# Earlier layer-norm statistics and filler products at the start of attention

## The diff under test

`statistics` is split off from `normalize` on VectorE. For batch 0 it still stands right ahead of `normalize`; for batches 1, 2 and 3 it stands in steps -5, -4 and -3. `normalize` keeps GpSimd's part, which still waits for the count of finished variances. Fillers, unread products of constants into a bank of the key buffers, come into TensorE's order: 14 in step -5, four each in steps -4 and -3, four after each of the six scores in step -2, and four after five of the six in step -1; 80 instead of 70 stand ahead of the list.

```diff
         project = [("project", (v - 7) // PER_BATCH)] if v >= 7 and v % PER_BATCH == 3 and v < UNITS else []
         b = (v - FIRST + 1) // PER_BATCH
         normal = [("normalize", b)] if (v - FIRST + 1) % PER_BATCH == 0 and 0 < b < BATCH else []
-        if v < -1:
-            return work + sum(S, []) + normal
+        busy = [("spin", v, n) for n in range(6)]
+        if v < -2:
+            return work + [("statistics", v - FIRST + 1)] + busy[0:1]
+        if v == -2:
+            return work + [item for n in range(6) for item in S[n] + busy[n:n + 1]] + normal
+        if v == -1:
+            return [S[0][0], S[1][0], busy[1], S[2][0], busy[2], S[3][0], busy[3]] + turns + [S[4][0], busy[4], S[5][0], busy[5]] + work
         return (N[0] + S[0] + S[1] + N[1] + S[2] + N[2] + S[3] + N[3] + normal + turns + N[4] + S[4] + project +
                 outputs + S[5] + work + N[5])
...
-    PLAN = [("normalize", 0)]
+    PLAN = [("statistics", 0), ("normalize", 0)]
     for v in range(FIRST, UNITS):
         PLAN += step_plan(v)
...
-            def normalize(b):
+            def statistics(b):
                 tiles = slice(QT * b, QT * (b + 1))
                 v_.wait_ge(x_loaded[b], 16)
                 for t in range(QT * b, QT * (b + 1)):
...
                 v_.tensor_scalar_add(variance[:, tiles], moments[:, tiles, 1], EPS).then_inc(variance_ready, 1)
+
+            def normalize(b):
                 if b == 0:
+                    tiles = slice(0, QT)
                     r, s = inverse[:, tiles], scratch[:, tiles]
...
+            def filler(v, n):
+                spin(pe, const, ps_keys[:, 0, :], 14 if v == FIRST else 4)
+
             pe.wait_ge(const.ready, 1)
-            spin(pe, const, ps_keys[:, 0, :], 70)
+            spin(pe, const, ps_keys[:, 0, :], 80)
```

More of the change, by code:

```diff
@@ L1149, in _ @@
                 what, of = item[0], item[1:]
-                if what in ("normalize", "rows", "stacks", "scores", "turns", "outputs", "project"):
-                    {"normalize": normalize, "rows": rows, "stacks": stacks, "scores": scores, "turns": turns,
+                if what in ("statistics", "normalize", "rows", "stacks", "scores", "turns", "outputs", "project"):
+                    {"statistics": statistics, "normalize": normalize, "rows": rows, "stacks": stacks, "scores": scores, "turns": turns,
                      "outputs": outputs, "project": project}[what](*of)
@@ L1297, in project @@
                 last.then_inc(front_made, 1)
+            def filler(v, n):
+                spin(pe, const, ps_keys[:, 0, :], 14 if v == FIRST else 4)
             pe.wait_ge(const.ready, 1)
-            spin(pe, const, ps_keys[:, 0, :], 70)
+            spin(pe, const, ps_keys[:, 0, :], 80)
             for item in PLAN:
                 what, of = item[0], item[1:]
-                if what != "normalize":
+                if what not in ("statistics", "normalize"):
                     {"rows": rows, "stacks": stacks, "values_in": values_in, "scores": scores, "turns": turns,
-                     "keys": keys, "outputs": outputs, "project": project}[what](*of)
+                     "keys": keys, "outputs": outputs, "project": project, "spin": filler}[what](*of)
 def macaron_kernel(nc, hidden, w_qkv, w_o, Wg, w1, w2, out):
```

## The computation

```python
def _layernorm(x, axis=-1, eps=1e-05):
    m = jnp.mean(x, axis=axis, keepdims=True)
    v = jnp.var(x, axis=axis, keepdims=True)
    return (x - m) / jnp.sqrt(v + eps)

def _L0_attn_ref(hidden_states, w_qkv, w_o):
    ...
    qkv = jnp.einsum('bsh,oh->bso', hidden_states, w_qkv)
    qkv = qkv.reshape(B, S, 3, num_heads, head_dim)
    ...
    scores = jnp.einsum('bhqd,bhkd->bhqk', q, k) * scale
    scores = jnp.where(causal, scores, jnp.finfo(scores.dtype).min)
    probs = jax.nn.softmax(scores, axis=-1)
    attn = jnp.einsum('bhqk,bhkd->bhqd', probs, v)
    ...
    return jnp.einsum('bsh,oh->bso', attn, w_o)

x = x + 0.5 * _L0_ffn_ref(_layernorm(x), Wg, w1, w2)
x = x + _L0_attn_ref(_layernorm(x), w_qkv, w_o)
x = x + 0.5 * _L0_ffn_ref(_layernorm(x), Wg, w1, w2)
```

## Where the time went without the edit

| | |
|---|---|
| time, median of 3 | 839.33 us (833.71 to 839.9) |
| the profiled execution's own time | 837.06 us |
| its span | 835.3 us |
| TensorE busy | 766.1 us, 92% of the span |
| VectorE busy | 443.1 us, 53% |
| ScalarE busy | 366.2 us, 44% |
| GpSimd busy | 310.9 us, 37% |
| mean granted TensorE clock | 0.966 |

### Its profile

One profiled execution on the slowest core, in us unless ns is written; L12 is line 12 of the kernel. 1 busy time (PEld: TensorE's weight loads), 2 busy tenths in 40 slices (PEclk: granted clock), 3 DMA queues, 4 the chain that ended last, 5 costly groups with the idle time before them and its releaser, 6 DMA issues. The chain is left out here.

```text
span 835.3 us, 15880 instructions
## 1 busy us (share of the span) xinstructions
PE 766.1 (92%) x6126; PEld 670.3 (80%) x6126; DVE 443.1 (53%) x848; ACT 366.2 (44%) x611; POOL 310.9 (37%) x363
## 2 busy tenths in 40 slices
PE   5789999999999987898998998886899999999997
PEld 3469999999999965565665664645799999999997
DVE  7766345544634225777677674259446345444530
ACT  3215445534534301456546556231246345544631
POOL 3154554463434252232132122102734544464133
PEclk9999999999999997799999999897999999999999
DMA  9424543354242144012222110070542652454122
GB/s 330 127 71 135 155 130 86 101 149 121 51 121 26 15 113 152 36 47 79 78 80 105 57 51 3 26 228 3 185 110 64 159 127 62 129 138 108 38 25 25
DMA packets 60070, 80.27 MB, mean 96 GB/s; under 512 B 11140, under 2 KB 46980, under 8 KB 59988
## 3 DMA queue, kind: packets, MB, share of 16 engines
q1 hardware_dynamic: 44660, 60.35, 21.6%
q0 software_dynamic: 15360, 19.23, 12.6%
HBM read 51.72 MB, written 19.01 MB: 85 GB/s over the span
## 5 line engine op out<-in xcount | busy, mean ns | idle before, releaser
L610 DVE SCALAR_TENSOR_TENSOR second_h_lo<-second_ps_h,second_h_hi 128x320 fp32r<-128x320 f32 x128 | 62.9, 492 | 104.5 <-ACT second_h_hi L469 104.5
L610 DVE SCALAR_TENSOR_TENSOR first_h_lo<-first_ps_h,first_h_hi 128x320 fp32r<-128x320 f32 x128 | 62.9, 492 | 104.5 <-ACT first_h_hi L469 104.5
L386 POOL DMA_INDIRECT after_first<-first_scaled,first_add_now x40 | 69.6, 1740 | 115.2 <-ACT first_scaled L462 112.0
L386 POOL DMA_INDIRECT out_dram<-second_scaled,second_add_now x40 | 69.2, 1729 | 115.5 <-ACT second_scaled L462 112.9
L1104 DVE TENSOR_REDUCE at_maxima<-at_ps_front 128x4 f32<-128x512 f32 (+2 forms) x96 | 96.8, 1039 | 20.9 <-PE at_ps_front L1232 20.7
L986 POOL TENSOR_SCALAR_AFFINE_SELECT at_probs<-at_probs 128x512 f32<-128x512 f32 x64 | 39.9, 635 | 142.4 <-ACT at_probs L1044 142.4
L721 PE MATMUL second_ps_o<-second_w_hi,second_h_hi 128*128 128x256 f32 x320 | 91.2, 285 | 0.0
L721 PE MATMUL first_ps_o<-first_w_hi,first_h_hi 128*128 128x256 f32 x320 | 91.1, 285 | 0.0
L721 PE MATMUL second_ps_o<-second_w_lo,second_h_hi 128*128 128x256 f32 x320 | 90.0, 281 | 0.0
L721 PE MATMUL second_ps_o<-second_w_hi,second_h_lo 128*128 128x256 f32 x320 | 90.0, 281 | 0.0
L721 PE MATMUL first_ps_o<-first_w_hi,first_h_lo 128*128 128x256 f32 x320 | 89.9, 281 | 0.0
(11 more groups left out here) (271 smaller groups left out, 1751.8 us busy)
## 6 DMA issues: line engine op xcount, KB each, us to landing
first_w_raw<-in_L_ffn_w_dram SPq DMA_DIRECT2D x16, 1024.0 KB, 8.7
second_w_raw<-in_L_ffn_w_dram SPq DMA_DIRECT2D x16, 1024.0 KB, 6.6
at_q_stack<-at_pre_hi SPq DMA_DIRECT2D x16, 256.0 KB, 2.5
at_k_stack<-at_pre_hi SPq DMA_DIRECT2D x16, 256.0 KB, 2.5
x<-_attn_hidden_states_dram SPq DMA_DIRECT2D x4, 512.0 KB, 6.0
normed_rows<-first_xn SPq DMA_DIRECT2D x4, 512.0 KB, 7.0
x<-after_first SPq DMA_DIRECT2D x4, 512.0 KB, 6.1
at_q_stack<-at_pre_lo SPq DMA_DIRECT2D x8, 256.0 KB, 2.8
```

Of the source, the lines that this page charges most:

```text
L386: pool.indirect_dma_start(sum_rows, bass.IndirectOffsetOnAxis(ap=add_now[par][:, s:s + 1], axis=0), scaled[par][:, s, :], None, bounds_che ...
L610: v.scalar_tensor_tensor(h_lo[:, f, a * HALF:(a + 1) * HALF], ps_h[:, f % 2, a, 0:HALF], 0.0, h_hi[:, f, a * HALF:(a + 1) * HALF].bitcast( ...
```

## On the chip

New time over old: 0.995, so faster.

The kernel after the change takes 833.23 us (median of 20 runs, 829.19 to 834.64). Twenty runs of the kernel before, among them the three of the table ahead, have a median of 837.34 us (833.71 to 839.9). The ratio is 0.995, with a 95% interval of 0.9938 to 0.9963: 4.1 us faster. The profiled execution has a span of 831.8 us, against 835.3 before.

The account below looks back on a forecast made before the run. At attention's start (310 to 345 us) VectorE or the stacks' transfers were taken to bound, not TensorE. Gains of 2.0, 1.9, 1.5 and nearly 0 sum to 5.4 us: 839.3 to 833.9 us, 828.5 to 838.8 in 8 of 10.

Parts of the forecast that it names:

- Stack products at full clock: At attention's start, first stack products run at full instead of lower clock: 2.5 us, of which 2.0 counted.
- Free there: Statistics moved into steps where VectorE waits 3.65 and 4.44 us were said to cost nothing there.
- they hide: Four unread products, 0.46 us, take less than one reduction of about 1 us, so hide while the clock holds.
- Statistics off the reductions: Batch 1's statistics leave their place between two units' maxima on VectorE: 1.9 us won.
- Full clock among the scores: Full clock between 330 and 345 us, where VectorE takes over as the limit: 1.5 us won.
- The statistics of batches 2 and 3: They leave steps in which TensorE is over 90% busy: gain nearly 0.
- The way to slower: Clock falls among sparse 64-row score products despite fillers; groups cost about 0.9 us in ten places: about 842 us.
- the gain passes whole to the end: All 5.4 us should reach the end, since the second feed-forward starts only after attention's last rows.
- The sum of 5.4 us: Total at attention's start: stack products 2.0, statistics 1.9, full clock 1.5, batches 2 and 3 nearly 0.

## Looking back

### Why the predicted 833.9 us came near, and which of its terms were wrong

The main cause of the 4.1 us lies between two units' score maxima. From the end of unit 0's maxima to the end of unit 1's the kernel before takes 9.71 us, in both of its traces, and the kernel after 7.15: 2.56 us won. With only the statistics moved it takes 8.29, with the clock still at 0.50 there: 1.42 us are the statistics, and the other 1.14 are the fillers that keep the clock at 1.00. VectorE's waits for scores in this stretch went from 1.39 us before to 1.87 with the statistics moved and to 0.82 after the whole change. From unit 1 to unit 3 another 0.6 to 1.1 us follow (21.92 and 21.41 us in the two traces of before, 20.79 after); they go with the fillers, since the three kernels with fillers among the scores took 20.76 to 20.79 there and the two with the statistics moved but no such fillers 21.57 and 21.70.

Neither part does it alone. By the end of unit 1's maxima, counted from attention's first statistics, the kernel before stood at 33.98 us in the trace whose clock did not fall ahead of the first scores (36.55 in the other), the statistics alone at 34.01, the fillers alone at 35.70 and the whole change at 32.33. The fillers alone, with the statistics in place, lengthened the stretch from unit 0 to unit 1 to 10.20 us, and the kernel took 834.74 us against 836.97, a ratio of 0.9983 whose interval reaches 1.0003; the statistics alone gave 835.3 us, ratio 0.9973 (0.9957 to 0.9988). The two are not ranked: their intervals overlap. That of the statistics alone also touches that of the whole change (0.9938 to 0.9963), so the division into parts rests on the traces, one of each kernel and two of the kernel before, and not on the times.

- **Stack products at full clock, counted as 2.0 us: the size failed.** The term was the query and key products of the first batch at the full clock, and it took the lower clock ahead of them as certain. It is not: in one trace of the unchanged kernel 310 to 320 us ran at 0.66 and the first scores came 18.98 us after attention's first statistics; in another the same stretch ran at 1.00 and they came at 16.34. After the change they come at 17.24. So the early part wins 1.74 us against one execution and loses 0.90 against the other. At the lower clock three products of 512 columns in a row take 1.28 us from start to start (312.99 to 314.27 before), 0.427 us each. The Trainium skill, page "TensorE: Matmul & The Clock Gate", section "Wait — 56ns, not 53.3ns?", gives 426.7 ns from start to start for 512 columns at 1.2 GHz; the trace agrees. The section "What's actually happening" of the same page in the Trainium skill says of the slow products at a kernel's start that their number varies from run to run of one kernel; the two traces show the like for a fall in the middle, 0.66 against 1.00.
- **"Free there", of the statistics, and "they hide", of four fillers: both failed ahead of the scores.** The prediction put the statistics at nothing in the early steps, where VectorE waits, and each group of four fillers at nothing beside a reduction. With the statistics alone at full clock the first scores stood at 17.02 us, 0.68 later than the 16.34 of the trace without an early fall; with the fillers alone at 17.28, 0.94 later, about the two groups of four ahead of the scores at 0.46 each. Together they cost 0.90. The 14 fillers did hide: the stack products begin 7.76 to 7.77 us after the first statistics in every trace.
- **Statistics off the reductions, 1.9 us: right place, 1.42 measured.** At half clock 0.48 us of the room turns into longer waits of VectorE for scores (1.87 us in the stretch instead of 1.39).
- **Full clock among the scores, 1.5 us: right place, 2.05 measured.** With the statistics moved and the early fillers kept, leaving out the fillers among the scores put the end of unit 3's maxima 2.21 us later than after the whole change; 0.16 of it was there by unit 0, and 2.05 came behind it.
- **The statistics of batches 2 and 3, nearly 0: held.** The maxima of units 3, 4 and 8 end 4.76, 4.76 and 4.80 us earlier by the timeline (at 362.68, 374.94 and 423.46 us before); batch 2's statistics stood ahead of unit 4's last maxima and batch 3's ahead of unit 8's.
- **The way to slower, a clock that falls in spite of the fillers, some 7 us for ten groups:** it did not come, 1.00 from 310 to 350 us. (The plan has eleven groups among the scores, and ten at 0.9 us would be 9.) It did come in part with the fillers alone, where the statistics leave TensorE idle for 1.67 us, and a group of four then took 1.04 us.
- **That the gain passes whole to the end: not in the profiled execution.** The first expert of the second feed-forward took 15.88 us instead of 14.35, at clocks of 0.75 and 0.91 over 590 to 595 and 595 to 600 us. The kernel with the statistics alone, without a filler, took 15.89 there, and the three kernels with all the fillers alone, or the moved statistics and part of the fillers, 14.35, so the fall does not go with the fillers; what brings it is not shown.

The sum of 5.4 us was therefore that of one execution (5.35 by unit 3, against 2.27 for the trace without an early fall) and too high for the median, and the start, a median of three at 839.33 us, was 2.0 us above the 837.34 of twenty. The two errors, 1.3 and 2.0 us, offset one another; that 833.9 stands so near 833.23 is in that much luck. How often the early fall comes, and so how the 4.1 us divide on average, was not measured and stays open.

### What to carry to other kernels

Here the stretch in which TensorE waits on VectorE gained from fillers only after VectorE's spare work had left the wait (8.29 to 7.15 us); before that they lengthened it (9.71 to 10.20). So clear the wait first, and try fillers then. A granted clock read from one trace is one execution's: take a second trace of the unchanged kernel before a fall of the clock goes into a sum. Work moved to an engine's idle time has to be checked against what runs beside it and what waits behind it in that engine's order.

### What the runs showed of the hardware

Batch 1's variance, an addition over 128x4 numbers that takes 0.17 us elsewhere, took 3.94 us after the change, and VectorE's next work ended with it. The timeline of the kernel after:

```profile
313.74 1.81 POOL L955 MEMSET at_q_stack<- 128x2048 f32 x1
...
314.27 3.94 DVE L1084 TENSOR_SCALAR at_variance<-at_moments 128x4 f32<-128x4 f32 x1
314.89 3.33 DVE L1072 TENSOR_TENSOR at_pre_lo<-at_ps_front,at_pre_hi 128x512 fp32r<-128x512 f32 x2
...
315.50 1.80 POOL L956 MEMSET at_k_stack<- 128x2048 f32 x1
...
317.24 0.95 POOL L959 MEMSET at_v_ones<- 128x1024 f32 x1
318.14 0.54 POOL L1000 MEMSET at_no_max<- 8x512 f32 x1
...
318.74 0.17 DVE L1084 TENSOR_SCALAR at_variance<-at_moments 128x4 f32<-128x4 f32 x1
```

It lasts until 318.21, as the last of GpSimd's memsets over 128 rows ends (317.24 and 0.95 us); batch 2's, once GpSimd has left its memsets, takes 0.17 again. With the statistics alone it took 4.38 us and delayed the low parts of the stacks: in the kernel before, with no variance ahead of them, they took 0.69 us each beside the same memsets. That is the likely source of the 0.68 us at the first scores. The Trainium skill, page "SBUF — State Buffer", section "Who interferes with whom", says that `tensor_scalar` can, when its operands allow it, take the port pair that VectorE shares with GpSimd, and that whichever of the two issued first then holds the pair for its whole instruction while the other blocks fully. The timeline agrees with such a block, over several memsets; a run with the memsets elsewhere was not made, so the port is argued and not shown.
